# Four gaps of a graph network kernel rewritten: ends of attention in five parts, layernorm, clearings and counts moved

### Which function is being tuned?

```python
x = x + relu(segment_sum(w_e * (ln(x) @ W0)[src], dst) + b0)          # GCN
x = x + hyperbolic(ln(x), src, dst)        # messages by a small network on each edge
def gat(x, W, a_src, a_dst, b):            # 8 heads of 8 values
    h = (x @ W).reshape(N, 8, 8)
    e = leaky_relu(alpha_s[src] + alpha_d[dst], 0.2)     # alpha = sum(h * a)
    ex = exp(e - segment_max(e, dst)[dst])
    alpha = ex / (segment_sum(ex, dst)[dst] + 1e-16)
    return segment_sum(h[src] * alpha, dst).reshape(N, 64) + b
x = x + gat(relu(gat(relu(gat(ln(x), ...)), ...)), ...)
h = ln(x)
for l in range(2):                          # 65 relations r
    agg  = segment_sum(h[src], dst * 65 + edge_type)     # (N, 65, 64)
    mean = agg / maximum(count, 1.0)
    h = relu(einsum('nrd,rdk->nk', mean, W_r[l]) + h @ root[l] + bias[l]) + relu(h @ res_W[l] + res_b[l])
x = x + h
```

### What was edited?

- `begin` is gone. Its layernorm is computed inside `prepare`, in front of the edge fields; x is loaded on ACT's queue at the start and kept from there. The result lies in `x_all`, from where the first projection reads (`source`).
- Clearings: 0 to 8 in `prepare`, 8 to 13 in `tile_order`, 13 to 22 in the first projection, the others in the histogram.
- `counts` are cleared one half by DVE, the other by ACT. The counts are stored as they are (`counted`); the store is awaited in `after_gcn`. The maximum and the reciprocal are taken in rel0 of the eight values per partition that a chunk needs.
- `columns_to_nodes` copies by DVE and ACT in turn.
- The sums of the hyperbolic layer and of the attentions are cleared by POOL in the projection ahead. In `edges_hyperbolic` ACT waits for the weights behind its first index casts.
- The ends of the first two attentions and the projections behind them become one stage, `attention_next`, in five parts of 20 tiles. The three bf16 parts of the target term are split for all nodes at once at its end.
- Turning back the rows of tiles is a stage of its own, its load issued before the third attention.
- The end of the third attention and its layernorm go into `typed_tables`, in five parts. Part 0 comes ahead of the first tile; DVE puts two steps of the next part behind each tile's copies, ACT one. The stage is a straight program without a loop.

The diff, cut:

```diff
+            @block.scalar
+            def _(act):
+                full, rest = N // P, N % P
+                act.dma_start(x[:, 0:full, :], g.x[0:full * P, :].rearrange("(t p) d -> p t d", p=P)).then_inc(x_in, 16)
+                act.wait_ge(padded, 6)
+                act.dma_start(x[0:rest, full, :], g.x[full * P:N, :]).then_inc(x_in, 16)
+                nc.scalar.preload_act_table_set("natural_log_exp_and_others")
+                act.wait_ge(x_in, 32)
+                act.dma_start(g.xs[:, :, :], x[:, :, :]).then_inc(x_out, 16)
+                layernorm_act(nc, act, g, h, sq, stat, asked, given)
...
+                dve.wait_ge(x_in, 32)
+                lanes = [Lane(dve, s) for s in lane_s]
+                layernorm_relu(nc, dve, g, lanes, x, h, sq, stat, asked, given, out=x, stored=x_out)
...
+                clear_buckets(nc, g, pool, 8, 13)
...
+                    if zeroed is not None:
+                        nc.gpsimd.memset(zeroed, 0.0)
+                    if clears:
+                        clear_buckets(nc, g, pool, *clears)
...
-                clear_buckets(nc, g, pool, 18, CLEARS)
+                clear_buckets(nc, g, pool, 22, CLEARS)
...
-                act.wait_ge(cleared, 3)
+                nc.scalar.activation(counts[:, NR // 2:NR], g.iota[0:R, 0:1].broadcast_to([R, NR // 2]), ACT.Copy, scale=0.0
+                                     ).then_inc(halved, 1)
+                act.wait_ge(cleared, 2)
...
-                v.memset(counts[:, :], 0.0).then_inc(cleared, 1)
                 v.memset(rec[:, :, :, :], 0.0).then_inc(cleared, 1)
                 v.tensor_copy(iota, g.iota[:, :]).then_inc(cleared, 1)
+                v.memset(counts[:, 0:NR // 2], 0.0).then_inc(cleared, 1)
                 dve.wait_ge(cleared, 3)
+                dve.wait_ge(halved, 1)
...
-                chain(nc.vector.tensor_scalar(g.node[:, :, 0:R], g.node[:, :, 0:R], 1.0, None, ALU.max))
-                chain(nc.vector.reciprocal(g.node[:, :, 0:R], g.node[:, :, 0:R]))
-
             @block.sync
             def _(sp):
-                sp.wait_ge(inverted, 2)
-                sp.dma_start(nodes_view(g.inv_count, slice(0, R)), g.node[:, :, 0:R]).then_inc(kept, 16)
-                sp.wait_ge(kept, 48)
+                sp.dma_start(nodes_view(g.counted, slice(0, R)), g.node[:, :, 0:R]).then_inc(g.counts_kept, 16)
...
+                dve.wait_ge(g.counts_kept, 16)
...
-                act.wait_ge(w_in, 16 * loads)
-                act.wait_ge(cleared, 6)
-                nc.scalar.activation(b3[:, 1:2], b3[:, 0:1], ACT.Copy, scale=0.5).then_inc(halved, 1)
-                act.wait_ge(halved, 1)
+
+                def weights_ready(c, q, i):
+                    if isinstance(c, int) and c == 0:
+                        act.wait_ge(w_in, 16 * loads)
+                        act.wait_ge(cleared, 5)
+                        nc.scalar.activation(b3[:, 1:2], b3[:, 0:1], ACT.Copy, scale=0.5).then_inc(halved, 1)
+                        act.wait_ge(halved, 1)
...
-                v.memset(g.sums[:, :, :], 0.0).then_inc(cleared, 1)
...
+                    nc.vector.tensor_copy(*node_rows(t)).then_inc(copied[0], 1)
+
+            @block.scalar
+            def _(act):
+                for t in range(1, NT // G, 2):
+                    act.wait_ge(turned, t + 1)
+                    nc.scalar.activation(*node_rows(t), ACT.Copy).then_inc(copied[1], 1)
...
-                v.memset(sums[:, :], 0.0).then_inc(cleared, 1)
...
+def end_arguments(v, end, lane, p):
+
+    tab, ad, top, own, num, den, seen = end.views(p)
+    lane.eng.wait_ge(end.loaded[p], 16)
+    lane.did(v.tensor_tensor(ad, tab[:, :, D:D + H], tab[:, :, D + H:D + 2 * H], ALU.add))
+    yield
+    lane.after()
+    lane.did(v.scalar_tensor_tensor(own, ad, LRELU, ad, ALU.mult, ALU.max))
+    yield
+    lane.after()
+    lane.did(v.tensor_tensor(ad, own, seen, ALU.max))
+    yield
+    lane.after()
+    lane.did(v.tensor_tensor(top, seen, ad, ALU.subtract))
+    yield
+    lane.did(v.tensor_tensor(own, own, ad, ALU.subtract))
+    ask(lane, end.asked)
+    yield
+
+
+def end_exponents(nc, act, end, p, asked):
+
+    tab, ad, top, own, num, den, seen = end.views(p)
+    act.wait_ge(end.asked, asked)
+    nc.scalar.activation(top, top, ACT.Exp).then_inc(end.given, 1)
+    nc.scalar.activation(own, own, ACT.Exp).then_inc(end.given, 1)
+
+
+def end_sums(v, end, lane, p, given):
+
+    tab, ad, top, own, num, den, seen = end.views(p)
+    lane.eng.wait_ge(end.given, given)
+    lane.did(v.tensor_tensor(den, den, top, ALU.mult))
+    yield
+    lane.after()
+    lane.did(v.scalar_tensor_tensor(den, den, 1e-16, own, ALU.add, ALU.add))
+    yield
+    lane.after()
+    lane.did(v.reciprocal(den, den))
+    yield
+    lane.after()
+    lane.did(v.tensor_tensor(top, top, den, ALU.mult))
+    yield
+    lane.did(v.tensor_tensor(own, own, den, ALU.mult))
+    yield
+    lane.after()
+    lane.did(v.tensor_tensor(by_head(num), by_head(num), over_head(top), ALU.mult))
+    yield
+    lane.did(v.tensor_tensor(by_head(tab[:, :, 0:D]), by_head(tab[:, :, 0:D]), over_head(own), ALU.mult))
+    yield
+    lane.after()
+    lane.did(v.tensor_tensor(num, num, tab[:, :, 0:D], ALU.add))
+    yield
+    lane.eng.wait_ge(end.told, 16)
+    lane.after()
+    lane.did(v.tensor_tensor(num, num, repeat(end.bv[:, :], PT), ALU.add))
...
+                nc.gpsimd.memset(sums[:, :], 0.0)
...
+                for p in range(PARTS):
+                    if p + 1 < PARTS:
+                        for _ in end_arguments(v, end, lane, p + 1):
+                            pass
+                    for _ in end_sums(v, end, lane, p, 2 * (p + 1)):
+                        pass
+                    lane.after()
+                    dve.sem_inc(ended, 1)
+                chain = Chain(dve, split)
+                dve.wait_ge(made_c, groups)
+                here = [g.gat_here[:, :, n, :] for n in range(3)]
+                for n in range(3):
+                    chain(v.tensor_copy(here[n], ad[:, :, :]))
+                    if n < 2:
+                        chain(v.tensor_tensor(ad[:, :, :], ad[:, :, :], here[n], ALU.subtract))
...
+                def load_part(p):
+                    sp.dma_start(end.tab[:, p % 2], g.gat_kept[:, part_of(p), :]).then_inc(end.loaded[p], 16)
+                    sp.dma_start(x[:, p % 2], g.xs[:, part_of(p), :]).then_inc(x_in[p % 2], 16)
+                load_part(0)
+                sp.dma_start(end.bv[:, :], bias.partition_broadcast(P)).then_inc(end.told, 16)
+                load_part(1)
                 load_relations(sp, w, weights, w_in)
-
-                def store(t, s, i):
+                for t in range(OWN_TILES):
+                    p = t // PT
+                    if t % PT == 0:
+                        sp.wait_ge(grown, p + 1)
+                        sp.dma_start(g.xs[:, part_of(p), :], x[:, p % 2]).then_inc(x_out[p % 2], 16)
+                    if t % PT == 1 and p + 2 < PARTS:
+                        sp.wait_ge(x_out[p % 2], 16 * (p // 2 + 1))
+                        sp.wait_ge(ended, p + 1)
+                        load_part(p + 2)
                     for q in (8, 7):
                         sem, value = copied(q, t)
                         sp.wait_ge(sem, value)
-                    sp.dma_start(rows[ds(t * P, P), :], res[:, s, :]).then_inc(put[s], 16)
-                pairs(sp, store, OWN_TILES)
+                    sp.dma_start(rows[t * P:(t + 1) * P, :], res[:, t % 2, :]).then_inc(put[t % 2], 16)
...
+                for _ in node_steps(0):
+                    pass
+                for t in range(2):
+                    keep(t)
+                for t in range(OWN_TILES):
+                    if t % PT == 0 and t // PT + 1 < PARTS:
+                        steps = node_steps(t // PT + 1)
+                    if t + 2 < OWN_TILES:
+                        keep(t + 2)
+                    copy_out(dve, v.tensor_copy, 1, t)
+                    for _ in range(2):
+                        next(steps, None)
...
+                def at_least(c, q, i):
+                    dve.wait_ge(step_a, c * 6 + 4)
+                    v.tensor_scalar(inv[:, q % 2, :], inv[:, q % 2, :], 1.0, None, ALU.max).then_inc(step_a, 1)
+
+                def invert(c, q, i):
+                    dve.wait_ge(step_a, c * 6 + 5)
+                    v.reciprocal(inv[:, q % 2, :], inv[:, q % 2, :]).then_inc(step_a, 1)
...
-                                 (choose, 2), (add(3), 0), (take, 2), (add(4), 0), (zero_ones, 3), (turned_ones, 3),
-                                 (add(5), 0), (keep, 2), (add(6), 0), (add(7), 0)])
+                                 (choose, 2), (add(3), 0), (take, 2), (add(4), 0), (zero_ones, 3), (at_least, 2),
+                                 (turned_ones, 3), (invert, 2), (add(5), 0), (keep, 2), (add(6), 0), (add(7), 0)])
```

529 lines of the change are left out of this document (319 added, 210 removed).

### What did one profiled run look like?

The page is one execution under the profiler, slowest core; times in us unless marked ns, Lnnn a source line. Parts: engine busy times, 40 slices in busy tenths (PEclk is TensorE's granted clock), DMA queues, the critical chain, the costliest instruction groups (busy, mean ns, idle before and its releaser), DMA issues. The chain is left out here.

```text
span 17585.5 us, 349788 instructions
## 1 busy us (share of the span) xinstructions
PE 11994.9 (68%) x77017; PEld 8962.3 (51%) x77018; DVE 12564.2 (71%) x30598; ACT 7334.8 (42%) x19046; POOL 11497.2 (65%) x11851
## 2 busy tenths in 40 slices
PE   4433338599997577776777767777687888844444
PEld 2222215366665466665666656666455555533333
DVE  7877769777777788887888878888765555534443
ACT  1111119555555466664666646666441222200000
POOL 2777750277775477774777747777407777767777
PEclk7555555677777555555665556655696787755555
DMA  6333334333335222222222222222395556621111
GB/s 227 96 94 94 94 79 123 105 103 102 103 103 93 70 58 58 58 58 64 58 59 58 58 65 58 58 58 58 108 413 137 177 175 175 174 60 26 26 26 32
DMA packets 1327025, 1689.35 MB, mean 96 GB/s; under 512 B 834959, under 2 KB 903311, under 8 KB 1293140
## 3 DMA queue, kind: packets, MB, share of 16 engines
q1 hardware_dynamic: 900151, 882.05, 17.2%
q0 software_dynamic: 412640, 597.16, 15.5%
q10 hardware_dynamic: 14112, 208.74, 3.1%
HBM read 1072.24 MB, written 618.81 MB: 96 GB/s over the span
## 5 line engine op out<-in xcount | busy, mean ns | idle before, releaser
L2160 POOL DMA_INDIRECT gat_from_src<-gat_src_dram,gat_src_at x4992 | 4818.5, 965 | 2122.4 <-issue 1520.4
L1635 POOL DMA_INDIRECT all_node<-hyp_dst_dram,hyp_src_at x1768 | 1716.5, 971 | 1380.7 <-ACT hyp_src_at L1653 853.2
L2909 PE MATMUL rel_ps_sum<-all_node,rel_msg 128*64 128x128 f32 x6656 | 1402.9, 381 | 1535.6 <-DVEq L2868 1506.9
L2731 POOL DMA_INDIRECT rel_from_src<-typed_dram,rel_src_at x1664 | 1691.5, 1017 | 1025.6 <-ACT rel_src_at L2746 526.3
L2383 PE MATMUL gat_ps_sum<-all_node,gat_msg 128*80 128x128 f32 x9984 | 2264.8, 420 | 42.4 <-DVE gat_msg L2277 8.1
L2909 PEld LDWEIGHTS rel_ps_sum<-all_node,rel_msg 128*64 128x64 f32 x6656 | 1121.0, 197 | 2033.7 <-DVEq L2868 1341.3
L2383 PEld LDWEIGHTS gat_ps_sum<-all_node,gat_msg 128*80 128x80 f32 x9984 | 2056.7, 251 | 102.6 <-issue 42.4
L1095 POOL DMA_INDIRECT bucket_dram<-all_node,order_index x1664 | 1611.6, 969 | 531.4 <-issue 506.8
L2731 POOL DMA_INDIRECT rel_from_src<-typed_next_dram,rel_src_at x1664 | 1585.0, 953 | 558.2 <-issue 493.0
L2325 DVE TENSOR_TENSOR gat_sums<-gat_sums,gat_ps_sum 80x128 f32 x4992 | 1391.3, 279 | 381.5 <-DVE gat_sums L2325 212.6
L2287 DVE TENSOR_TENSOR_SCAN gat_ps_log<-gat_masks,gat_top,gat_ps_log 8x1024 f32<-8x1024 bf16 x624 | 1461.8, 2343 | 225.2 <-DVE gat_sums L2325 216.6
(11 more groups left out here) (536 smaller groups left out, 26887.7 us busy)
## 6 DMA issues: line engine op xcount, KB each, us to landing
typed_dram<-typed_res SPq DMA_DIRECT2D x98, 2080.0 KB
typed_next_dram<-rel_res ACTq DMA_DIRECT2D x98, 2080.0 KB
gat_relrow<-in_rows_dram SPq DMA_DIRECT2D x624, 256.0 KB
all_node<-gcn_table_dram SPq DMA_DIRECT2D x1664, 48.0 KB
gat_from_src<-gat_src_dram,gat_src_at POOLq DMA_INDIRECT x4992
bucket_dram<-by_dst_zero POOLq DMA_DIRECT2D x48, 1326.0 KB, 6.4
gsum_rec<-bucket_dram SPq DMA_DIRECT2D x221, 288.0 KB, 2.7
all_node<-lo_rows_dram SPq DMA_DIRECT2D x221, 256.0 KB
```

The costliest lines, as they stand in the source:

```text
L1635: nc.gpsimd.indirect_dma_start(from_dst[:, q, k, :], None, g.hyp_dst[:, :], bass.IndirectOffsetOnAxis(ap=src_at[:, q, k:k + 1], axis=0)).t ...
L2160: nc.gpsimd.indirect_dma_start(from_src[:, q, k, :], None, g.gat_src[:, :], bass.IndirectOffsetOnAxis(ap=src_at[:, q, k:k + 1], axis=0)).t ...
L2731: nc.gpsimd.indirect_dma_start(from_src[:, q, k, :], None, table[:, :], bass.IndirectOffsetOnAxis(ap=src_at[:, q, k:k + 1], axis=0)).then_ ...
L2909: last = nc.tensor.matmul(ps_sum[0:D, k, :], msg[:, q % 2, k, :], member[:, q, k, :], start=True, stop=True)
```

### What were the times without the change?

| | us |
|---|---|
| median of 3 runs | 17611.45 |
| lowest and highest | 17606.42 and 17614.69 |
| profiled execution, its time | 17587.28 |
| profiled execution, span of the instructions | 17585.5 |
| busy: PE / DVE / ACT / POOL | 11994.9 / 12564.2 / 7334.8 / 11497.2 |

### What was predicted before the run?

POOL's gathers bound the long stages and DMA the tables, so only gaps between stages yield time. Terms sum to -276.5 us, from 17587.28 to 17310.8; with the 24.2 us offset to the median 17335, range 17280 to 17400.

### Faster or slower?

Run time went down by 1.5%.

The changed kernel runs in 17349.1 us (median of 4 runs, 17338.06 to 17356.76) against 17611.68: ratio 0.9851, 95% interval 0.9834 to 0.9868, 262.6 us less. Measured once more on another chip, the same two programs gave 17349.92 against 17571.08, ratio 0.9876 [0.9859, 0.9892]. 17335 was forecast, in 17280 to 17400. The total was hit, but only because one gain that I had not seen made up for four terms that I had too high. Part of it is the offset too: I had carried the 24.2 us by which the profiled execution before lies under its median, and the profiled execution after lies 11.0 us under its own. Execution against execution, 17310.8 was forecast and 17338.06 measured.

A forecast was written before the change was run, and what follows sets the result against it.

The forecast's parts named there:

- POOL's rhythm of 1.27 us unchanged in the first relation stage: Expected sign in the changed profile: time per POOL gather with its issue stays 1.27 us in that stage.
- Begin, -31: Kernel start: layernorm moved ahead of edge preparation, partly hidden behind loads, saves 31 us (bounds -38 to -13).
- clearings, +3 and -11: Nine clearings beside the first projection cost 3 us (0 to +20); the histogram, losing four, saves 11 (5 to 12).
- Rival B: Hidden transfers aren't hidden: x +18, clearings +17, count store +16; 17386 if all, 17360 half; chance 0.2, shared with another rival.
- After the order, -80: Order's end: clamp, reciprocal and store wait leave the path, saving 80 us; the store beside GCN chunks costs +3 (0 to +19).
- The reciprocals, 0, upper +83: First relation stage: two small DVE steps in each of 208 chunks, covered by DVE's free time, cost 0; uncovered +83.
- Rival D: Reciprocals come back: the two steps wait in DVE's fixed order, +83 us, 17418; chance 0.05.
- Hyperbolic edges, -22: Start of the hyperbolic edges: ACT's index casts come first, so POOL starts earlier and doesn't stop again; at worst -5.
- Attentions, -10.7 and -87: First attention's clear of sums moves to POOL, -10.7; two attention ends fused with next projections, -87 (35 to 50 each).
- The rule against the change: POOL clears contend with DVE instructions of two SBUF inputs, so DVE would stand still, about +12; the sum has 0.
- Tables, -32.5: Third attention's end moves into the table stage: -92.1, +15.5, +19.4, traffic +18.7, pairs of steps sticking out +6; bounds -60, +20.
- Rival E: Table stage: DVE steps open gaps in PE's work, keeping its clock low; 17659, slower; chance 0.03 with the like.

The follow-up runs named there:

- run 2: Changed kernel with the counts stored from ACT's queue instead of SP's; the GCN sum took 565.0 us, against 577.1 in the changed kernel.
- run 3: Changed kernel with the counts stored by POOL in 20 pieces, one every two chunks; the GCN sum took 553.4 us, 23.7 less than in the changed kernel.
- run 1: Changed kernel with the stage `begin`, the load of x and the share of clearings as before; the order's first issue at 365.10 us (changed kernel 346.36).
- run 5: Changed kernel with the relation stages' matrix of targets made by a tensor_tensor of two SBUF operands instead of a tensor_scalar; first relation stage 99.7 us longer.
- run 9: As run 5, but the tensor_tensor's second operand, the lane number, lies in PSUM; first relation stage 2167.9 us, mean gather 968 ns against 1039.
- run 10: Changed kernel with only the scalar operand of the matrix-of-targets tensor_scalar in PSUM; mean gather 991 ns, instruction 0.756 us.
- run 6: Changed kernel with the matrix of targets made by a tensor_scalar taking elements 128 apart; instruction 1.30 us (0.75 before the edit), first relation stage 114.6 us longer.

### Why the prediction came out

- **What bounds it.** Right: stages in which POOL issues gathers kept their length within 10 us, one excepted, and what was cut from the gaps came off the end. One reading was off: "POOL's rhythm of 1.27 us unchanged in the first relation stage". That is the attentions' rhythm; the first relation stage had 1.32 us (2197.5 over 1664 gathers) and now has 1.29.
- **Begin, -31, and clearings, +3 and -11.** The mechanism was right, two sizes were off. The first cast of the edge rows was to be near 58 and is at 64.17, since x lands at 33.1. The nine clearings cost 14.3 us, close to the upper end of the bound (+20), not 3: share 0.36 was the average before, and it said nothing of how long the weights' load and the stores wait beside a clearing. Rival B, "hidden transfers aren't hidden", is most of what happened: 7, 11 and 25 us where it had 18, 17 and 16, so 43 of its 51. The -11 of the histogram was right to a tenth.
- **After the order, -80.** The failed step is "the 40 us store now runs beside the first chunks", priced at +3 of 0 to +19. It costs 27.9, beyond the range: in rows 5 it had been seen alone, and its price as traffic for others could be bounded by its own 40.6 us, not by 19. Runs 2 and 3 show it: 12 us less in another queue, 24 less when it is spread.
- **The reciprocals, 0, upper +83.** Wrong, to the good side: -44.9. The failed step is "DVE has 766 us free ... so I count nothing": I weighed only DVE's busy time. A step of DVE can also lengthen or shorten POOL's instructions by where it puts its neighbours. The sign was luck: nothing in the sum said that the shift would shorten them. Rival D did not occur.
- **Hyperbolic edges, -22.** POOL's start came 21.9 us earlier relative to the stage, exactly as summed. The stage of gathers was 2263.5 us instead of 2254.1. Its mean gather rose from 971 to 976 ns, and 1768 times that is 9 us. What the gathers of over 1.0 us take beyond 0.952 rose from 31.0 to 40.4 us in sum, so it is the same effect. The new code of the stage is not the cause: in runs 1 and 3 it is the same code, and the stage took 2253.8 and 2254.8.
- **Attentions, -10.7 and -87.** Right: -13.3 and -83.0. The fused stage is DVE's, as summed, with 10.45 us a part where I had 9.3.
- **The rule against the change.** The Trainium skill, "GPSIMD Engine Reference", 1. Specifications, names contention of POOL with DVE instructions of two SBUF inputs. I had put it on the clears, worth 12 us of DVE's time. The rows show none of it: beside POOL's clear of 10.76 us at 7932.03 the five steps of two inputs on 128x160 take 0.32 to 0.33 us, as the same steps do behind it. The rule holds, by runs 5 and 9, but the other way from the one I priced: POOL's gathers wait for DVE. The same line of the Trainium skill's page names a second case, instructions in a 2-port mode. The 0.75 us tensor_scalar, of one input besides its scalar, may be one, since POOL also waits with the scalar in PSUM (run 10). Whether the strided form of run 6 at 1.30 us is one, or its scalar counts as a second input, no run shows.
- **Tables, -32.5.** Right in sign, -19.9. The start was 34.9 us (forecast 36.6). The step that was too small is "four or five pairs ... stick out: +6": they cost 17.2, as three or four tiles in a row take 6.0 to 6.5 us. Traffic, waits and the rest take 26.3, where I had 18.7. Rival E's low clock did not come: 0.95.

The range held by luck: errors of 18, 25, 10 and 13 us stood against one of 45. Without that one the time would have been 17394, at the range's upper end.

### What carries over to other kernels?

A store taken off the path still occupies the DMA engines: bound what it costs its neighbours by its own length, and spread it over a stage that leaves them room. Where one engine's issues set the pace, look at the spread of their durations (0.95 to 1.6 us here) and at what the other engine runs then, at the start of each issue above all, before counting small steps there at nothing. And when a sum comes out right, compare it term by term: here five of nine were off by about 10 us or more.

### What the chip showed that I had not expected

- A gather on POOL of 0.95 us that begins while DVE runs a tensor_tensor with both operands in SBUF ends 0.83 us behind it; one that is 0.2 us old by then is not touched. 208 instructions over 128x1024, longer by 0.46 and 0.55 us each, made the stage 99.7 and 114.6 us longer. Beside one of the same length with an operand in PSUM the gather keeps its length (954 ns where they meet, run 9).
- In the same program the second relation stage took 2095.7 us in one execution and 2127.5 in another (gathers 955 and 975 ns on average), the first 2152.6 and 2154.7. The attentions were 8.5 to 9.1 us shorter each in the second. It is the same wait of POOL: what the gathers of over 1.0 us take beyond 0.952 is 7.2 and 39.0 us in the second relation stage, 64.4 and 36.0 in the attentions. Which of the two comes is not explained.
- A store of 12800 rows of 260 bytes, 40.6 us alone, delays loads of a small record: it is used 34.5 us after its issue in the same queue, 13.5 in another, 2.8 without the store (runs 2 and 3: loads issued at 2512.74 and 2507.80, used at 2526.21 and 2510.55).
